# Attention and mixture of experts on one core: x scaled ahead of the scatter, values projected a step later, maxima transposed behind the product

## The chip, the cores and the metric

The kernel runs on one core of a Trainium2 chip. The metric is the time of one execution in device microseconds (us); lower is better. A core has five engines that run their own instruction streams in the order written and meet at semaphores only: TensorE (PE), VectorE (DVE), ScalarE (ACT), GpSimd (Pool), and SyncE (SP), which starts most transfers.

## The reference

One layer of a transformer on 4096 tokens of width 256, in float32: causal attention with one head of width 256, and then a mixture of 8 experts of which each token uses its best 2.

```python
x = L0_attn_in_features                                   # (1, 4096, 256)
x = x + _L0_attn_ref(_layernorm(x, axis=-1), Wq, Wk, Wv, Wo)
x = x + _L0_ffn_ref(_layernorm(x, axis=-1), Wg, W1, b1, W2, b2)

# _L0_attn_ref
Q = x @ Wq.T; K = x @ Wk.T; V = x @ Wv.T
scores = jnp.where(causal, jnp.einsum('bqd,bkd->bqk', Q, K) * scale, -jnp.inf)
out = jnp.einsum('bqk,bkd->bqd', jax.nn.softmax(scores, axis=-1), V) @ Wo.T

# _L0_ffn_ref
probs = jax.nn.softmax(jnp.einsum('bsd,de->bse', input, Wg), axis=-1)
top_vals, top_idx = jax.lax.top_k(probs, 2)
y = relu(input @ W1[e] + b1[e]) @ W2[e] + b2[e]            # for the two chosen experts e
out = sum over both of (top_val / sum of the two top_vals) * y
```

## The kernel before

**Attention.** The tokens form 16 pairs of 128-token tiles. A pair is called p when it is prepared and b when its 256 queries attend. Block b attends in b + 1 units: unit (b, 0) is the diagonal, unit (b, i) has the keys of pair i - 1. There are 136 units, and one written-out loop over steps s = 0 to 155 that each engine walks in the same order. Unit u has its scores made at step u (`scores`, 12 products on PE), and its product with the values at `PV_STEP`, five or more steps later (`weigh_values`, 9 or 12 products). In between ACT copies the scores to SBUF (`save_scores`), DVE keeps a running maximum (`running_max`) and subtracts the block's maxima (`shift`), ACT takes the exponential and a rounded high part (`exps`, `p_high`), and DVE the low part that rounding left (`p_low`). Every product is made of three with high and low parts.

**The maxima of a block.** `first(b)` and `last(b)` are the steps of a block's first and last unit. After `last(b)` PE transposes the maxima over key rows (`transpose_max`, step `last(b) + 1`), DVE reduces them to one per query (`max_of_queries`), PE transposes them back over all partitions (`spread_max`, step `last(b) + 2`), and ACT copies them out (`save_max`). `running_max` of the next block's first unit overwrites `block_max` and so waits for `max_t_ps` of that transposition.

**Preparing a pair.** At `T_STEP[p]` PE transposes the normalised x of pair p (`transpose_x`); ACT and DVE split it (`xt_high`, `xt_low`, which gives `xt_done`). `queries(p)` run at `Q_STEP[p]`, `values(p)` at `V_STEP[p]`; ACT and DVE split the values (`v_high`, `v_low`, which gives `v_done`). At the end of step `T_STEP[p]` DVE takes the statistics of pair p + 2 (`x_statistics`), Pool makes scale and bias of them (`x_scale`), and ACT applies these at the end of the next step (`normalise`).

**Routing.** Some steps after its last product a block is normalised again, its experts are chosen, and at `R_STEP[b]` PE counts its rows per expert (`rank`), DVE makes slots (`slots`), and Pool prepares rows and writes them to DRAM with four indirect transfers (`prepare_rows`, `scatter`).

**PSUM banks as locks.** `take` makes PE wait until the last user of a bank has been read. `x_bank` goes between `transpose_x` (free at `xt_done`) and `queries` (free at `q_done`). `r_bank` goes between `values` (free at `v_done`) and `rank` (free at `slots_ready`).

```python
def take(bank, free_at):
    if bank[0] is not None:
        pe.wait_ge(*bank[0])
    bank[0] = free_at
```

Within a step PE's order is values, queries, transposes of x, rank, scores, transposes of maxima, product with values. ACT's is `v_high`, `q_high`, `xt_high`, `save_max`, `p_high`, `save_scores`, `exps`, the normalisation of a block, `normalise`.

The steps that the change touches: `T_STEP` of pairs 2 to 15 is 0, 1, 3, 6, 10, 15, 21, 28, 35, 42, 49, 56, 63, 70. `Q_STEP` is 2, 4, 7, 11, 16, 22, 29, 37, 46, 56, 67, 79, 92, 106. `R_STEP` of blocks 0 to 14 is 9, 12, 16, 21, 27, 34, 42, 51, 61, 72, 84, 97, 111, 126, 142. `last(b) + 1` is 1, 3, 6, 10, 15, 21, 28, 36, 45, 55, 66, 78, 91, 105, 120, 136.

**Experts.** From about 528 us on, 71 tiles of 128 rows are read back and run through their expert, one turn of some 3.5 us each. This part is not changed.

Of the kernel before, what the change touches and what calls it, by code (L numbers as in the profile page):

```python
# [14 lines left out]
NP2 = NT // 2  # L15
# [30 lines left out]
T_STEP = (None, None, 0, 1, 3, 6, 10, 15, 21, 28, 35, 42, 49, 56, 63, 70)  # L46


def first(b):
    return b * (b + 1) // 2  # L50


def last(b):
    return first(b) + b
# [37 lines left out]

SLOT, HELD = ring_slots()
Q_STEP = [None, None] + [max(T_STEP[p] + 1, first(p - 1) + 1) for p in range(2, NP2)]
V_STEP = [None, None] + [T_STEP[p] + 1 for p in range(2, NP2)]

OUT_STEP = [PV_STEP[last(b)] + 1 for b in range(NP2 - 1)]
X2_STEP = [s + 1 for s in OUT_STEP]
# [16 lines left out]
def moe_block(nc, x, wq, wk, wv, wo, wg, w1, b1, w2, b2, out):  # L115
# [4 lines left out]
    with es:  # L120
# [171 lines left out]
        def at_step(steps, s):  # L292
            return [n for n, at_s in enumerate(steps) if at_s == s]
# [18 lines left out]
        def slot(u):  # L312
            return ring[:, SLOT[u], 0:width(u)]
# [148 lines left out]
        def _(pe):  # L462
# [14 lines left out]
# [4 lines that stand above are left out]
# [57 lines left out]
            def transpose_max(b):  # L538
                pe.wait_ge(block_max_done, b + 1)
                if b > 0:  # L540
                    pe.wait_ge(max_all_done, b)
                for j in range(2):
                    ins = nc.tensor.transpose(ps_m[:, j * P:(j + 1) * P], block_max[:, j * P:(j + 1) * P], ident[:])
                ins.then_inc(max_t_ps, 1)
# [8 lines left out]
            def weigh_values(u):  # L553
                b, i = UNITS[u]
                if i == 0:
                    pe.wait_ge(v_done, b + 1)
                    pe.wait_ge(logit_ready, b)
                pe.wait_ge(p_done, u + 1)
                for j in range(2):
                    if i == 0:  # L560
                        parts = [(2 * b, 0)] if j == 0 else [(2 * b, P), (2 * b + 1, 2 * P)]
                    else:
                        parts = [(2 * (i - 1) + a, a * 2 * P + j * P) for a in range(2)]
                    for n, (kt, col) in enumerate(parts):
                        hi, lo = p_hi[:, u % 2, col:col + P], ring_lo[:, SLOT[u], col:col + P]
                        end = i == b and n == len(parts) - 1
                        nc.tensor.matmul(ps_o[:, j], hi, v_hi[:, kt], start=i == 0 and n == 0, stop=False,  # L567
                                         skip_group_check=True)
                        nc.tensor.matmul(ps_o[:, j, 0:VL], hi, v_lo[:, kt], start=False, stop=False,  # L569
                                         skip_group_check=True)  # L570
                        ins = nc.tensor.matmul(ps_o[:, j], lo, v_hi[:, kt], start=False, stop=end,  # L571
                                               skip_group_check=True)
                ins.then_inc(pv_done, 1)
# [68 lines left out]
            for s in range(END):  # L642
                for p in at_step(V_STEP, s):
                    values(p)
                for p in at_step(Q_STEP, s):
                    queries(p)
                for p in at_step(T_STEP, s):
                    take(x_bank, (xt_done, p + 1))
                    transpose_x(p, ps_x)
                for b in at_step(R_STEP, s):  # L650
                    if b == TAB:
                        count_rows(b)
                    rank(b)
                if s == COPY_STEP:
                    spread_tables(0)
                if s < NU:
                    scores(s)
                for b in range(NP2):
                    if s == last(b) + 1:
                        transpose_max(b)  # L660
                    if s == last(b) + 2:
                        spread_max(b)
                if s in PV_AT:
                    weigh_values(PV_AT[s])
                if s == ROWS_STEP:
                    transpose_rows(0, 0, 1)
                if s == ROWS_STEP + 2:
                    transpose_rows(1, 1, 1)
# [78 lines left out]
        def _(act):  # L747
# [105 lines left out]
            for s in range(END):  # L853
                for p in at_step(V_STEP, s):
                    v_high(p)
# [72 lines left out]
        def _(dve):  # L928
# [29 lines left out]
            def running_max(u):  # L958
                b, i = UNITS[u]
                dve.wait_ge(scores_saved, u + 1)  # L960
                quarters = lambda n: slot(u)[:, n * P:n * P + 2 * P]
                if i == 0:
                    ends = ring[:, SLOT[u]].rearrange("p (k n) -> p k n", n=2 * P)[:, :, 0:P]
                    V.tensor_tensor(ends, ends, causal[:, None, :].to_broadcast([P, 2, P]), ALU.add
                                    ).then_inc(masked, 1)
                    dve.wait_ge(masked, b + 1)
                    if b > 0:
                        dve.wait_ge(max_chain, u)
                        dve.wait_ge(max_t_ps, b)
                        apart(dve)  # L970
                    ins = V.tensor_tensor(to3(block_max[:], P),
                                          to3(slot(u)[:, 0:2 * P], P), ends, ALU.max)
                else:
                    dve.wait_ge(max_chain, u)
                    so_far = block_max[:, None, :].to_broadcast([P, 2, 2 * P]) if i == 1 else pair_max[:]
                    ins = V.tensor_tensor(pair_max[:], to3(slot(u), 2 * P), so_far, ALU.max)  # L976
                ins.then_inc(max_chain, 1)
                if i == b:
                    dve.wait_ge(max_chain, u + 1)
                    if b == 0:  # L980
                        dve.sem_inc(block_max_done, 1)
                    else:
                        apart(dve)
                        V.tensor_tensor(block_max[:], pair_max[:, 0], pair_max[:, 1], ALU.max).then_inc(block_max_done, 1)

            def max_of_queries(b):
                dve.wait_ge(max_t_ps, b + 1)
                V.tensor_reduce(q_max[:], to3(ps_m[:, 0:2 * P], P), AX.X, ALU.max).then_inc(q_max_done, 1)
# [200 lines left out]
            for s in range(END):  # L1189
                for b in at_step(OUT_STEP, s):  # L1190
                    attention_out(b)
                    x1_statistics(b)
                for p in at_step(V_STEP, s):
                    v_low(p)
                for p in at_step(Q_STEP, s):
                    q_low(p)
                for p in at_step(T_STEP, s):
                    xt_low(p, ps_x)
                for b in at_step(L_STEP, s):
                    choose(b)  # L1200
                for b in at_step(R_STEP, s):
                    slots(b)
                    if b == TAB:
                        first_table()
                if s == COPY_STEP:
                    copy_tables(0)
                for b in range(NP2):
                    if s == last(b) + 1:
                        max_of_queries(b)
                u = unit_ahead(s, LOW_AHEAD)  # L1210
                if u is not None:
                    p_low(u)
                u = unit_ahead(s, SUB_AHEAD)
                if u is not None:
                    shift(u)
                if s < NU:
                    running_max(s)
                for p in at_step(T_STEP, s):
                    if p + 2 < NP2:
                        x_statistics(p + 2)  # L1220
                for e in at_step(W1_STEP, s - W1_WAIT):
                    w1_low(e)
                for e in at_step(W2_STEP[:EARLY_W2], s - 1):
                    w2_low(e)
                if s == ROWS_STEP:
                    fx_low(0, 0)
                if s == ROWS_STEP + 2:
                    fx_low(1, 1)
# [98 lines left out]
        def _(pool):  # L1327
# [113 lines left out]
            for s in range(END):  # L1441
                for b in at_step(OUT_STEP, s):
                    x1_scale(b)
                for b in at_step(L_STEP, s):
                    masks(b)
                for b in at_step(R_STEP, s):
                    prepare_rows(b)
                    scatter(b)
                for p in at_step(T_STEP, s):
                    if p + 2 < NP2:  # L1450
                        x_scale(p + 2)

            pool.wait_ge(tab_ready, 1)

# [50 lines left out]
```

## Time and profile before

| what | value |
|---|---|
| median of three runs | 798.36 us (794.72 to 799.64) |
| the profiled execution | 796.24 us, of which 794.5 us between its first and last instruction |
| granted TensorE clock over the span | 0.974 of full speed |
| PE, DVE, ACT, Pool busy | 93%, 71%, 52%, 37% of the span |

The profile records one execution. A row of the timeline gives the start from the span's first instruction, the length, engine, line, operation and names; `x2` says that so many alike follow each other, and what stands in brackets is how long the engine sat idle before, and what ended that. A line of the view of waits gives who waited for what: us in total, times, longest us. Names in rows differ from the code's in a few places: `ring_lo` as an input beside `xt_hi` is the weight of the values, `wa_hi` that of the queries, `ps` any PSUM bank.

### The profile page before, as it was taken

The numbers are of one execution on the slowest core, as the hardware profiler recorded it, in microseconds if no ns is written. First come the engines' busy times: TensorE is split into PE (matmuls) and PEld (weight loads), VectorE is DVE, ScalarE is ACT, GpSimd is POOL, SyncE is SP. The second block draws the span as 40 slices with busy tenths as digits, with TensorE's granted clock in tenths as the row PEclk, the third lists the DMA queues.
The fourth block names the chain that finished last, engine by engine and source line by source line (L and its number), as shares of the span: only waits on it lengthen the run. The fifth ranks groups of instructions, "written<-read, shape, count | busy, mean of one in ns | idle before, by whom it ended". The sixth has DMA issues, their size and how long they took to land.

```text
span 794.5 us, 18239 instructions
## 1 busy us (share of the span) xinstructions
PE 737.1 (93%) x5534; PEld 700.3 (88%) x5535; DVE 563.7 (71%) x1429; ACT 415.9 (52%) x837; POOL 295.6 (37%) x448
## 2 busy tenths in 40 slices
PE   6888898999798999999999996988999999999994
PEld 5878898999798999999999996867989899888994
DVE  3577687777677686858687798796766666666663
ACT  4446565665566565656565676663433333334332
POOL 6125555445142322404031220403554444444443
PEclk9999899999999999999999999899999999999998
DMA  6111121212101000101010333852566545445443
GB/s 203 50 28 54 54 68 55 68 41 68 41 28 41 28 27 29 34 21 42 14 31 24 85 129 93 281 173 36 80 130 102 74 73 80 76 73 75 73 74 40
DMA packets 46122, 55.53 MB, mean 70 GB/s; under 512 B 4832, under 2 KB 41440, under 8 KB 45792
## 3 DMA queue, kind: packets, MB, share of 16 engines
q1 hardware_dynamic: 31664, 35.17, 15.2%
q0 software_dynamic: 13568, 18.90, 14.0%
q8 instruction: 40, 0.66, 0.3%
q10 hardware_dynamic: 816, 0.53, 0.2%
q14 instruction: 34, 0.28, 0.1%
HBM read 30.43 MB, written 24.15 MB: 69 GB/s over the span
## 4 chain that ended last, share of the span: by engine, by line
PE 72%; DVE 14%; issue 5%; ACT 3%; POOL 2%; DMA 1%; DVEq 1%; POOLq 0%; ACTq 0%
PE ps L469 45%; PE ps L567 7%; PE ps L571 6%; PE ps L569 6%; PE ps L691 4%; PE ps L535 2%; DVE pair_max L976 2%; DVE x L1019 2%; DVE ring L1002 2%; DVE ring_lo L932 2%; POOL xg_rows L1438 1%; DVE stat L1030 1%; DVE w_lo L932 1%; DMA wg_sb<-in_L_ffn_Wg 1%; ACT p_hi L791 1%
## 5 line engine op out<-in xcount | busy, mean ns | idle before, releaser
L567 PE MATMUL ps<-v_hi,p_hi 128*128 128x266 f32 x528 | 159.3, 302 | 14.5 <-DVE ring_lo L932 13.5
L1461 POOL DMA_INDIRECT out<-y_sb,xf x71 | 110.7, 1559 | 157.9 <-ACT y_sb L900 94.1
L469 PE MATMUL ps<-q_hi,xt_hi 128*128 128x256 f32 (+1 forms) x544 | 155.7, 286 | 0.5 <-ACT ring L775 0.5
L469 PE MATMUL ps<-q_lo,xt_hi 128*128 128x256 f32 (+1 forms) x544 | 154.2, 283 | 0.0
L469 PE MATMUL ps<-q_hi,xt_lo 128*128 128x256 f32 (+1 forms) x544 | 153.9, 283 | 0.0
L571 PE MATMUL ps<-v_hi,ring_lo 128*128 128x266 f32 x528 | 153.6, 291 | 0.0
L569 PE MATMUL ps<-v_lo,p_hi 128*128 128x264 f32 x528 | 152.8, 289 | 0.0
L932 DVE TENSOR_TENSOR ring_lo<-ring,p_hi 128x512 fp32r<-128x512 f32 (+1 forms) x136 | 91.0, 669 | 49.7 <-ACT p_hi L791 49.5
L567 PEld LDWEIGHTS ps<-v_hi,p_hi 128*128 128x128 f32 x528 | 102.0, 193 | 20.4 <-issue 10.9
L775 ACT COPY ring<-ps 128x512 f32<-128x512 f32 (+1 forms) x136 | 78.1, 574 | 68.5 <-PE ps L469 68.5
L469 PEld LDWEIGHTS ps<-q_hi,xt_hi 128*128 128x128 f32 x544 | 104.3, 192 | 0.8 <-ACT ring L775 0.7
L469 PEld LDWEIGHTS ps<-q_lo,xt_hi 128*128 128x128 f32 x544 | 104.5, 192 | 0.0
L469 PEld LDWEIGHTS ps<-q_hi,xt_lo 128*128 128x128 f32 x544 | 104.5, 192 | 0.0
L569 PEld LDWEIGHTS ps<-v_lo,p_hi 128*128 128x128 f32 x528 | 103.0, 195 | 0.0
L571 PEld LDWEIGHTS ps<-v_hi,ring_lo 128*128 128x128 f32 x528 | 102.4, 194 | 0.0
L891 ACT ACTIVATE ht_hi<-ps 128x512 fp32r<-128x512 f32 x71 | 42.5, 599 | 108.0 <-PE ps L691 106.3
L791 ACT CAST p_hi<-ring 128x512 fp32r<-128x512 f32 (+1 forms) x136 | 82.6, 607 | 24.0 <-PE ps L571 22.9
L469 PE MATMUL ps<-w_hi,ht_hi 128*128 x284 | 85.7, 302 | 2.8 <-DVE w_lo L932 2.8
L785 ACT ACTIVATE ring<-ring 128x512 f32<-128x512 f32 (+1 forms) x136 | 84.5, 621 | 6.4 <-DVE ring L1002 5.0
L1438 POOL DMA_INDIRECT xg_rows<-rows,slot_i x64 | 72.8, 1138 | 27.4 <-issue 14.3
L1002 DVE TENSOR_TENSOR ring<-ring,max_all 128x512 f32<-128x512 f32 x120 | 82.1, 684 | 0.0
L1398 POOL TENSOR_SCALAR x_var<-mv 128x2 f32<-128x2 f32 x16 | 5.1, 321 | 205.2 <-DVE mv L1036 205.0
(211 smaller groups left out, 1679.0 us busy)
## 6 DMA issues: line engine op xcount, KB each, us to landing
xf<-xg_rows SPq DMA_DIRECT2D x71, 130.0 KB, 2.5
w_lo<-in_L_ffn_W SPq DMA_DIRECT2D x16, 512.0 KB, 4.0
x_res<-in_L_attn_in_features SPq DMA_DIRECT2D x16, 256.0 KB, 2.9
out<-x SPq DMA_DIRECT2D x16, 256.0 KB, 2.2
ring<-in_L_attn_in_features SPq DMA_DIRECT2D x8, 256.0 KB, 2.8
b_sb<-in_L_ffn_b SPq DMA_DIRECT2D x1, 2048.0 KB, 9.2
x_early<-in_L_attn_in_features SPq DMA_DIRECT2D x6, 256.0 KB, 6.5
out<-y_sb,xf POOLq DMA_INDIRECT x71, 3.8
```

The costliest lines, as they stand in the source:

```text
L469: ins = nc.tensor.matmul(dst, a, b, start=start and k == 0, stop=stop and k == n - 1, skip_group_check=not check)
L567: nc.tensor.matmul(ps_o[:, j], hi, v_hi[:, kt], start=i == 0 and n == 0, stop=False, skip_group_check=True)
L569: nc.tensor.matmul(ps_o[:, j, 0:VL], hi, v_lo[:, kt], start=False, stop=False, skip_group_check=True)
L571: ins = nc.tensor.matmul(ps_o[:, j], lo, v_hi[:, kt], start=False, stop=end, skip_group_check=True)
L775: copy(slot(u), ps_s[:, u % 2, 0:width(u)]).then_inc(scores_saved, 1)
L785: nc.scalar.activation(slot(u), slot(u), ACT.Exp, scale=SCALE).then_inc(exp_done, 1)
L791: copy(p_hi[:, u % 2, 0:width(u)], slot(u)).then_inc(p_hi_done, 1)
L891: nc.scalar.activation(ht_hi[:, u % 2].rearrange("p c n -> p (c n)"), f_h[:, u % 2], ACT.Relu).then_inc(ht_hi_done, 1)
L932: return V.tensor_tensor(dst, src, high.bitcast(F32), ALU.subtract)
L1002: ins = V.tensor_tensor(to3(slot(u), 2 * P), to3(slot(u), 2 * P), m, ALU.subtract)
L1438: G.indirect_dma_start(out=xg, out_offset=bass.IndirectOffsetOnAxis(ap=slot_i[:, j, c:c + 1].bitcast(U32), axis=0), in_=rows[:, j, :], in_ ...
L1461: G.indirect_dma_start(out=out, out_offset=bass.IndirectOffsetOnAxis(ap=xf[:, u, C_TOK:C_TOK + 1].bitcast(U32), axis=0), in_=y_sb[:, u], i ...
```

## The change

Three parts. (1) `values(p)`, with `v_high` and `v_low`, runs two steps behind `transpose_x(p)` where it ran one behind. (2) On PE `transpose_max` goes behind the step's product with values, and on DVE `max_of_queries` goes behind the step's `running_max`; `spread_max` stays. (3) On Pool `x_scale` goes ahead of `prepare_rows` and `scatter` of the same step. With (1), `V_STEP` becomes 2, 3, 5, 8, 12, 17, 23, 30, 37, 44, 51, 58, 65, 72.

```diff
-V_STEP = [None, None] + [T_STEP[p] + 1 for p in range(2, NP2)]
+V_STEP = [None, None] + [T_STEP[p] + 2 for p in range(2, NP2)]
...
                 for b in range(NP2):
-                    if s == last(b) + 1:
-                        transpose_max(b)
                     if s == last(b) + 2:
                         spread_max(b)
                 if s in PV_AT:
                     weigh_values(PV_AT[s])
+                for b in range(NP2):
+                    if s == last(b) + 1:
+                        transpose_max(b)
...
-                for b in range(NP2):
-                    if s == last(b) + 1:
-                        max_of_queries(b)
                 u = unit_ahead(s, LOW_AHEAD)
                 if u is not None:
                     p_low(u)
...
                 if s < NU:
                     running_max(s)
+                for b in range(NP2):
+                    if s == last(b) + 1:
+                        max_of_queries(b)
...
+                for p in at_step(T_STEP, s):
+                    if p + 2 < NP2:
+                        x_scale(p + 2)
                 for b in at_step(R_STEP, s):
                     prepare_rows(b)
                     scatter(b)
-                for p in at_step(T_STEP, s):
-                    if p + 2 < NP2:
-                        x_scale(p + 2)
```

## Rows read from the trace of the kernel before

**Rows 1.** The page: span, and busy time of the engines.
```profile
span 794.5 us, 18239 instructions
...
PE 737.1 (93%) x5534; PEld 700.3 (88%) x5535; DVE 563.7 (71%) x1429; ACT 415.9 (52%) x837; POOL 295.6 (37%) x448
```

**Rows 2.** View of waits, whole span: total us, times, longest us.
```profile
ACT ring L753 <- POOL x_bias L1371: 13.6, 6, 4.4
...
PE ps L543 <- DVE block_max L984: 10.1, 5, 3.9
...
PE ps L469 <- DVE xt_lo L932: 6.7, 6, 2.4
...
PE ps L486 <- DVE q_lo L932: 1.4, 1, 1.4
```

**Rows 3.** Timeline, steps 42 to 45, all engines.
```profile
191.40 0.25 DVE L943 BATCH_NORM_AGGREGATE mv<-stat 128x2 f32<-128x6 f32 x2
191.76 1.10 POOL L1438 DMA_INDIRECT xg_rows<-rows,slot_i  x1 [0.79 <-POOL rows L1429]
...
198.30 0.20 POOL L1371 TENSOR_TENSOR x_bias<-x_bias,x_rstd 128x2 f32<-128x2 f32 x1
198.53 1.09 ACT L753 ACTIVATE ring<-ring,x_bias,x_rstd 128x256 f32<-128x256 f32 x2 [4.40 <-POOL x_bias L1371]
...
202.64 0.44 PE L543 MATMUL ps<-ident,block_max 128*128 128x128 f32 x2 [3.94 <-DVE block_max L984]
```

**Rows 4.** Windows: stretch, length, engines' busy us, granted clock, DMA share, GB/s.
```profile
130.80:134.40 3.60, 3.56 (x19) 3.59 (x20) 3.35 (x14) 2.25 (x6) 2.77 (x5) 0.59 0.24 67
202.60:206.00 3.40, 3.36 (x17) 3.36 (x18) 1.78 (x4) 0.10 (x1) 0.00 (x0) 0.58 0.03 7
240.90:244.00 3.10, 3.09 (x26) 3.09 (x27) 0.69 (x1) 1.33 (x3) 0.00 (x0) 1.00 0.26 85
```

**Rows 5.** Timeline, steps 22 to 25, and PE's first product of block 6.
```profile
125.58 1.09 ACT L753 ACTIVATE ring<-ring,x_bias,x_rstd 128x256 f32<-128x256 f32 x2 [3.33 <-POOL x_bias L1371]
...
130.84 0.36 PE L567 MATMUL ps<-v_hi,p_hi 128*128 128x266 f32 x1 [1.97 <-DVE ring_lo L932]
...
155.28 0.37 PE L567 MATMUL ps<-v_hi,p_hi 128*128 128x266 f32 x1 [0.24 <-DVE ring_lo L932]
```

**Rows 6.** Timeline, step 29: values, the queries behind them, their low part.
```profile
143.04 0.41 PE L469 MATMUL ps<-ring_lo,xt_hi 128*128 128x272 f32 x2
...
144.54 0.28 PE L469 MATMUL ps<-xt_hi,wa_hi 128*128 128x256 f32 x1
...
145.68 0.71 DVE L932 TENSOR_TENSOR v_lo<-ps,v_hi 128x528 fp32r<-128x528 f32 x1 [0.99 <-ACT v_hi L765]
```

**Rows 7.** Timeline, steps 49 to 51, all engines.
```profile
220.49 0.61 ACT L765 CAST v_hi<-ps 128x528 fp32r<-128x528 f32 x1
...
222.10 0.25 DVE L943 BATCH_NORM_AGGREGATE mv<-stat 128x2 f32<-128x6 f32 x2
...
223.09 0.17 PE L579 MATMUL ps<-mask,upper 128*128 128x16 bf16 x1
...
224.76 0.22 POOL L1371 TENSOR_TENSOR x_bias<-x_bias,x_rstd 128x2 f32<-128x2 f32 x1
225.01 1.09 ACT L753 ACTIVATE ring<-ring,x_bias,x_rstd 128x256 f32<-128x256 f32 x2 [2.28 <-POOL x_bias L1371]
```

**Rows 8.** Timeline of ACT: two more normalisations that waited for Pool.
```profile
79.38 1.09 ACT L753 ACTIVATE ring<-ring,x_bias,x_rstd 128x256 f32<-128x256 f32 x2 [0.66 <-POOL x_bias L1371]
...
172.81 1.10 ACT L753 ACTIVATE ring<-ring,x_bias,x_rstd 128x256 f32<-128x256 f32 x2 [2.20 <-POOL x_bias L1371]
```

**Rows 9.** Timeline of PE: the longest wait of values, step 7.
```profile
53.44 0.60 PE L469 MATMUL ps<-ring_lo,xt_hi 128*128 128x272 f32 x1 [2.38 <-DVE xt_lo L932]
```

**Rows 10.** Timeline of PE: the last block's maxima, steps 136 and 137.
```profile
485.39 0.44 PE L543 MATMUL ps<-ident,block_max 128*128 128x128 f32 x2 [1.38 <-DVE block_max L984]
...
487.15 0.38 PE L549 MATMUL ps<-ident,q_max 128*128 128x128 f32 x2
```

## The prediction

> **What bounds the kernel now.** I read the page first, then the view of waits, then the timeline around each long wait, then windows for the clock. PE is busy 93% of the span [rows 1], so a change pays only where it closes a hole in PE's stream, and costs where it opens one. The view of waits names the holes that the three parts aim at [rows 2]: the transposes of maxima wait 10.1 us for DVE's `block_max`, products wait 6.7 us for `xt_low`, and ACT's `normalise` waits 13.6 us for Pool's scale. These totals are no price yet; what ended each wait in its own stage decides.
>
> **A hole costs more than its length.** Behind the wait of 3.94 us the granted clock is 0.58 over 3.4 us [rows 3, 4], which is mostly the lower level, 1.2 GHz. PE loses (1 - 0.58) x 3.4 = 1.4 us there. Behind a wait of 1.97 us it is 0.59 over 3.6 us, 1.5 us lost [rows 4, 5]. Behind a wait of 1.4 us, which ended at 240.9, it stays at 1.00 [rows 2, 4]. So a hole of 2 us or more costs 1.4 us on top; for one between 1.4 and 2 us I keep 0 to 1.4 us.
>
> **Part 3, Pool's scale ahead of the scatter.** `T_STEP` and `R_STEP` share steps 21 and 42 only, so only two scatters are passed. At step 42 the statistics of pair 13 are there at 191.65 (191.40 + 0.25), but Pool has started four transfers and comes to the scale behind them; it ends at 198.50, ACT stands 4.40 us in front of `normalise`, and the exponentials, the running maximum and PE's transposition behind it wait in turn, PE for 3.94 us [rows 3]. The scale alone is five small operations, 1.8 us from the last transfer's end, so with the change it ends by 193.6, before ACT reaches it (198.53 - 4.40 = 194.13). The chain goes, and no other wait is late there: gain 3.94 + 1.4 = 5.3 us. At step 21 it is the same: ACT waits 3.33 us until 125.58, and PE's first product of the next block starts 1.97 us late and then runs at the low clock [rows 4, 5]. Where `normalise` does not wait, the same product of block 6 waits 0.24 us [rows 5]. Gain 1.97 + 1.5 - 0.24 = 3.2 us. The price: each scatter starts as much later as Pool waits for the statistics and scales, some 4 us. It hangs on nothing near: the next work on Pool's queue comes with the next block, and the slots that a scatter frees are filled two blocks on. I take 0; SP's queue is not passed.
>
> **Part 2, maxima behind the product.** The product needs only `p_low`, made a step before, so PE works 1.5 us where it waited. Of the 10.1 us, 3.94 is counted above. In the first hundred microseconds DVE and ACT are the late ones, and PE, having run its product early, meets the same engines at the next operation; I count 0 there (below). At the end, step 136, PE waits 1.38 us; now the last block's maxima are transposed at about the same time, since `block_max` sets it, but `spread_max` follows at once and not 1.76 us later behind a product [rows 10]. DVE's reduction between takes some of that: gain 0.7 us, by estimate, between 0 and 1.38. The added wait: on DVE the second half of `running_max` of a block's first unit waits for transposes that come 1.5 us later, and behind it stand `max_of_queries`, `x_statistics` and the next step's `p_low`. PE waits for that at `spread_max`, but has a unit's scores, mostly queries as well, to run first: 1.4 to 2.9 us against two short DVE operations. I count 0; it is a rival below.
>
> **Part 1, values two steps behind.** It removes little. At step `T_STEP + 1` the queries of the pair before follow the values for pairs 3 to 9, and they share `x_bank` with the transposition, so `take` makes them wait for the same `xt_low`. The 2.38 us in front of the values [rows 9] stand in front of the queries now. For pair 2 the next transposition inherits the wait. What is left is two waits of 0.4 us at steps 50 and 71, which the product behind them inherits, since its `p_low` is not ready earlier.
>
> What it adds is at `r_bank`. `V_STEP` and `R_STEP` shared step 16 before, where queries stood between; with the change they share 12, 51 and 72, with nothing between. PE runs the values and stands in front of `rank` until `v_high` and `v_low` are through, and the scores stand behind `rank`. From the first of the values to the end of `v_low` is 145.68 + 0.71 - 143.04 = 3.35 us, of which PE works 144.54 - 143.04 = 1.50 [rows 6]. **The plain price is 1.9 us of hole** each time.
>
> At step 51 it is worse. ACT takes `v_high` at the head of step 51, behind `normalise` of pair 14 at the end of step 50, and that waits for Pool until 225.01, because DVE has the statistics only at 222.35 [rows 7]. It ends at 226.10; then come two copies of logits (some 0.3), the cast (0.61) and `v_low` (0.71): `rank` cannot start before 227.7, against 223.09 now [rows 6, 7]. Hole 4.6 us, clock 1.4, sum 6.0. At the low end Pool is 0.7 us quicker and the clock holds: 3.9.
>
> At step 72 no `normalise` is left (pair 17 does not exist): 1.9 us, and 0 to 1.4 for the clock; I take 0.9, sum 2.8. At step 12 `normalise` of pair 8 ends at 80.47 behind Pool's scatter [rows 8], so `rank` comes about 2.6 us later than now. But two steps on, DVE and ACT wait for Pool anyway, which has that block's scatter to do; by my estimate 1.2 us of the delay reaches PE's next hole, and as the values stand behind that hole and not before it, the two cancel. I take 0 for all steps up to 17, with -2 to +3 as bounds.
>
> At steps 37 and 58 `v_high` stands behind a `normalise` that waits (172.81 + 1.10 [rows 8]; the other alike), and DVE, which stands in `v_low`, comes later to `p_low`: 0.6 us each, between 0 and a whole `normalise`, 1.1. I take 1.2.
>
> **The sum.** Gains 5.3 + 3.2 + 0.7 = 9.2. Losses 6.0 + 2.8 + 1.2 = 10.0. Net +0.8 us: the profiled execution, 796.24 us with 1.7 us around its span of 794.5 [rows 1], would take 797.0. It lies 2.1 us under the median of the runs, 798.36; on the median the forecast is **799 us**, no change. A measurement of this kernel can tell about 1%, 8 us, from no change.
>
> The Trainium skill speaks against the change here: TensorE: Matmul & The Clock Gate, section "HAM oscillation — how this bites in real kernels", says that a kernel whose work between idle stretches is short pays the change of clock again at each of them. The trace agrees for the holes of 1.97 and 3.94 us and not for the one of 1.4 us [rows 2 to 5]. By that rule step 72 would cost 3.3 instead of 2.8, and the sum would be +1.3.
>
> **Rivals.**
> (a) *The stall at `rank` is plain*: `normalise` of pair 14 is ready in time, so steps 51 and 72 cost 1.9 us each and no clock, and steps 37 and 58 nothing. For it: `normalise` waits on one slow chain of DVE and Pool. Against: no part of that chain is touched. -9.2 + 3.8 = -5.4: 793 us. Chance 0.17.
> (b) *The locks cost nothing*, since something hides the wait for `v_done`: -9.2, 789 us. Against: the order on PE leaves nothing between. Chance 0.06.
> (c) *Every named wait goes*: 10.1 + 6.7 us, four times the clock's 1.4, 3.2 for step 21: some 25 us, 773. Against: `x_bank`, and DVE at its limit early on. Chance 0.03.
> (d) *The chain of maxima becomes late*, the other side. If `q_max` is not ready when PE has run queries and scores, PE stands at `spread_max` at each of some 12 boundaries, for up to the 1.5 us by which the transposes move: 12 x 1.5 = 18, to 817 us. It decides from the point where DVE needs more than 1.4 us between the transposes and `q_max`; two operations of half a microsecond stand there. Chance 0.05.
> (e) *Part 3 is without effect*, because the scale, now first, stands waiting for statistics that come late, and the scatter behind it delays the next block: 9.2 less 8.5 gained, +9.3, 808 us. Against: at step 42 the statistics end at 191.65 [rows 3]. Chance 0.04.
>
> **How the numbers follow.** The forecast keeps 0.65. Its own range takes the bounds: gains up to 1 us more, step 51 at 3.9, step 72 at 1.9, steps 37 and 58 at 0, early steps -2 give -10.2 + 5.8 - 2 = -6; the upper ends (6.6, 3.3, 2.2, +3, gains 1 us less) give +7. With a microsecond or two for the scatter of runs this is 791 to 805.5, which takes in (a). Left out are (c), (d), (e) and most of (b). Faster by over 1% (under 790.4): (b) mostly, (c), a part of (a): 0.11. Slower by over 1% (over 806.3): (d), (e) mostly: 0.08. Within: 0.81.
>
> **What would show it.** Right: no wait of `normalise` behind a scatter at steps 22 and 43, and no long wait of the transposes of maxima at step 45; a hole in front of `rank` (or of its weight load) at steps 12, 51, 72, the second over 4 us, with a granted clock near 0.6 behind it; the wait for `xt_low` still there, in front of the queries. Wrong: `rank` without a hole; holes in front of `spread_max`; the wait for `xt_low` gone from the view of waits. The likeliest error is the size at step 51, since it hangs on Pool's pace, and the early steps, where all engines wait for each other in turn.

## The result and the profile after

The change takes 799.77 us (median of 20 runs, 797.88 to 803.85) against 798.01 us before (20 runs, 794.72 to 799.85). The ratio is 1.0031, with a 95% interval of 1.002 to 1.0043: some 2.5 us slower, which 20 runs tell from nothing although it is less than either kernel's own spread. (The ratio comes from all the runs; the two medians alone lie 1.8 us apart.)

The page after, which answers to [rows 1], and its view of waits, which answers to [rows 2]:

```profile
span 798.0 us, 18239 instructions
...
PE 736.8 (92%) x5534; PEld 699.6 (88%) x5535; DVE 563.9 (71%) x1429; ACT 414.9 (52%) x837; POOL 294.3 (37%) x448
...
PE ps L567 <- DVE ring_lo L933: 16.3, 26, 4.5
...
ACT ring L754 <- POOL x_bias L1372: 16.2, 6, 3.7
...
PE ps L579 <- DVE v_lo L933: 11.3, 3, 5.0
...
PE ps L469 <- DVE xt_lo L933: 3.8, 4, 2.6
```

The transposes of maxima, 10.1 us of waiting before, are no longer among PE's long waits, and a new line has come: `rank` (line 579) waits three times, 11.3 us together, for `v_low`. The waits of products for `xt_low` have fallen from 6.7 to 3.8 us, but 2.0 of the difference only changed its name (a transposition of x waits now). ACT's `normalise` waits longer than before, 16.2 against 13.6 us.

The timeline after shows the three holes, with the normalisations and `v_high` in front of the first two and `v_low` in front of the second:

```profile
79.54 1.09 ACT L754 ACTIVATE ring<-ring,x_bias,x_rstd 128x256 f32<-128x256 f32 x2 [3.75 <-POOL x_bias L1372]
80.84 0.59 ACT L766 CAST v_hi<-ps 128x528 fp32r<-128x528 f32 x1
82.31 0.17 PE L579 MATMUL ps<-mask,upper 128*128 128x16 bf16 x1 [4.95 <-DVE v_lo L933]
...
214.79 0.25 DVE L944 BATCH_NORM_AGGREGATE mv<-stat 128x2 f32<-128x6 f32 x2
...
217.84 1.09 ACT L754 ACTIVATE ring<-ring,x_bias,x_rstd 128x256 f32<-128x256 f32 x2 [3.56 <-POOL x_bias L1372]
219.14 0.59 ACT L766 CAST v_hi<-ps 128x528 fp32r<-128x528 f32 x1
219.76 0.71 DVE L933 TENSOR_TENSOR v_lo<-ps,v_hi 128x528 fp32r<-128x528 f32 x1 [2.94 <-ACT v_hi L766]
220.61 0.17 PE L579 MATMUL ps<-mask,upper 128*128 128x16 bf16 x1 [4.53 <-DVE v_lo L933]
...
295.71 0.17 PE L579 MATMUL ps<-mask,upper 128*128 128x16 bf16 x1 [1.84 <-DVE v_lo L933]
```

Read the second stretch from top to bottom: the statistics end at 215.04, Pool's scale lets `normalise` start at 217.84, `v_high` stands behind it, `v_low` behind that, and `rank` behind that. It is the chain of [rows 7], with PE now at its end. The clock behind the three holes, to be held against [rows 4]:

```profile
82.30:86.00 3.70, 3.69 (x20) 3.70 (x21) 1.15 (x6) 0.66 (x2) 1.79 (x6) 0.50 0.02 4
220.60:224.00 3.40, 3.39 (x19) 3.40 (x20) 1.71 (x6) 0.49 (x2) 1.51 (x6) 0.54 0.03 5
295.70:299.70 4.00, 3.99 (x23) 4.00 (x24) 2.18 (x7) 1.08 (x2) 2.11 (x6) 0.57 0.00 0
```

The gain came where it was looked for. Steps 42 to 45, where [rows 3] had ACT wait 4.40 and PE 3.94 us:

```profile
192.53 0.20 POOL L1372 TENSOR_TENSOR x_bias<-x_bias,x_rstd 128x2 f32<-128x2 f32 x1
...
192.76 0.60 ACT L754 ACTIVATE ring<-ring,x_bias,x_rstd 128x256 f32<-128x256 f32 x1 [1.81 <-POOL x_bias L1372]
...
194.22 1.10 POOL L1439 DMA_INDIRECT xg_rows<-rows,slot_i  x1 [0.79 <-POOL rows L1430]
...
198.37 0.38 PE L543 MATMUL ps<-ident,block_max 128*128 128x128 f32 x2
```

The scale now comes before the scatter. `normalise` still waits 1.81 us for it, but the transposes of maxima start without a wait.

**Where the time went, step by step.** The scores of a step are the same work in both kernels, so the start of a step's first scores product in both timelines says how far one is ahead. Taken where both have made the values of the same pairs:

```
step                       0       17      24      27      31      33      44      47      52      66      73      135
before, us                24.65  101.67  125.06  136.54  152.01  156.47  194.28  210.48  226.16  273.63  296.76  480.95
after, us                 25.15  102.70  126.05  133.91  149.41  154.75  192.59  203.16  225.19  273.29  300.29  484.61
after - before            +0.50   +1.03   +0.99   -2.63   -2.60   -1.73   -1.69   -7.32   -0.97   -0.34   +3.53   +3.66
```

Two steps down, by 3.6 us (24 to 27) and 5.6 us (44 to 47), are part 3. Two steps up, by 6.35 us (47 to 52) and 3.9 us (66 to 73), are `rank` at steps 51 and 72. The last product of the attention comes 3.4 us later than before, and the experts take the same time.

### The profile page after: what moved, and what is told of

Same layout as the page of the kernel before. It is cut to its first block, busy times and chain, and to the rows that moved or that the text cites. A ratio compares the mean times of both kernels' runs of the same rounds, so it can differ in the third digit from the quotient of the medians.

```text
span 798.0 us, 18239 instructions
## 1 busy us (share of the span) xinstructions
PE 736.8 (92%) x5534; PEld 699.6 (88%) x5535; DVE 563.9 (71%) x1429; ACT 414.9 (52%) x837; POOL 294.3 (37%) x448
## 4 chain that ended last, share of the span: by engine, by line
PE 67%; DVE 15%; issue 6%; POOL 5%; ACT 5%; DMA 1%; DVEq 1%; POOLq 0%; ACTq 0%
PE ps L469 42%; PE ps L567 6%; PE ps L571 6%; PE ps L569 6%; PE ps L692 4%; POOL xg_rows L1439 2%; PE ps L535 2%; DVE ring_lo L933 2%; DVE pair_max L977 2%; DVE ring L1003 2%; DVE x L1020 1%; DVE stat L1031 1%; DVE w_lo L933 1%; DMA wg_sb<-in_L_ffn_Wg 1%; ACT p_hi L792 1%
## 5 line engine op out<-in xcount | busy, mean ns | idle before, releaser
L469 PE MATMUL ps<-q_hi,xt_lo 128*128 128x256 f32 (+1 forms) x544 | 155.5, 286 | 0.0
L1439 POOL DMA_INDIRECT xg_rows<-rows,slot_i x64 | 69.9, 1092 | 27.5 <-issue 14.6
L469 PE MATMUL ps<-w_hi,ht_lo 128*128 x284 | 79.9, 281 | 0.0
```

What stands on the lines that cost most here:

```text
L469: ins = nc.tensor.matmul(dst, a, b, start=start and k == 0, stop=stop and k == n - 1, skip_group_check=not check)
L1439: G.indirect_dma_start(out=xg, out_offset=bass.IndirectOffsetOnAxis(ap=slot_i[:, j, c:c + 1].bitcast(U32), axis=0), in_=rows[:, j, :], in_ ...
```

## The experiments

The theory: the three parts open and close separate holes. Part 3 gains at steps 22 and 43; part 1 removes nothing, since `x_bank` hands its wait on, and loses at `r_bank`. Rivals: values two steps behind cost everywhere; the chain of maxima becomes late; part 2 carries the gain. Each kernel was timed in five rounds beside the kernel before on the same chip. There were three such sets, on three chips, with medians of 797.05 to 797.89 us for the kernel before, so kernels are compared by their ratios; these come from all the runs and are not quotients of the medians.

| kernel | median, us | ratio to before (95% interval) |
|---|---|---|
| part 1 alone | 811.08 | 1.0181 (1.0149 to 1.0213) |
| part 2 alone | 790.91 | 0.9924 (0.9897 to 0.9951) |
| part 3 alone | 789.76 | 0.9918 (0.9897 to 0.994) |
| parts 2 and 3 | 785.44 | 0.9871 (0.9847 to 0.9895) |
| all, three pairs' values put back | 787.05 | 0.9885 (0.9862 to 0.9907) |
| all, `rank` behind the scores | 798.77 | 1.0025 (1.0007 to 1.0043) |
| all, `normalise` a step later | 791.13 | 0.9911 (0.9881 to 0.9942) |
| all, queries a step later | 798.98 | 1.0036 (1.0015 to 1.0057) |
| parts 2 and 3, `normalise` later | 785.69 | 0.9863 (0.9835 to 0.9892) |
| the same from pair 8 on | 787.92 | 0.9874 (0.9848 to 0.9899) |

**Part 3 alone.** The kernel before with this:

```diff
+                for p in at_step(T_STEP, s):
+                    if p + 2 < NP2:
+                        x_scale(p + 2)
                 for b in at_step(R_STEP, s):
                     prepare_rows(b)
                     scatter(b)
-                for p in at_step(T_STEP, s):
-                    if p + 2 < NP2:
-                        x_scale(p + 2)
```

> Part 3 alone: Pool scales x ahead of the scatter; values and maxima stay as before. Theory (the three parts are separate holes in PE's stream): ACT's normalise no longer waits behind the scatter at steps 22 and 43, the 3.94 us wait of the transposes of maxima at step 45 goes with its low clock, and the 1.97 us wait at step 25 goes: 8.5 us faster than the kernel before, about 789.5 us. Rival (the gain at step 45 needs the maxima behind the product as well, since block_max stays late): only about 3 to 5 us faster, 793 to 795 us, with a wait of over 1 us left at step 45.

0.9918, some 6.5 us. The wait at step 45 is gone without part 2, so the rival falls:

```profile
197.11 0.44 PE L543 MATMUL ps<-ident,block_max 128*128 128x128 f32 x2
```

In its timeline steps 24 to 27 give 3.6 us and steps 44 to 47 5.5, together 9.1. The timed gain is smaller, and its interval, 0.6 to 1.03%, ends at 8.2 us, so a part of what the one execution shows is not in the median. (In that execution the span itself is only 5.8 us shorter, 788.7 against 794.5: its first scores start 3.0 us later and its first turns of the experts take 1.5 us more, neither of which part 3 touches.)

**Part 2 alone and parts 2 and 3.** The two hunks on PE and DVE, without and with the hunk on Pool.

> Part 2 alone: transposes of maxima behind the product, the rest as before. Theory (as the two kernels without part 1 differ by 4 us in their profiles, 3.4 of them at steps 10 to 16): these 3.5 us come here too, and at step 45 the product of 1.5 us runs inside the 3.94 us wait: 5 to 6 us faster than before, about 792 us. Rival (part 2 pays only behind part 3): 797 to 798 us.

> Parts 2 and 3 without part 1: values stay one step behind the transposes. Theory: part 2 is worth 0 to 1 us beside part 3 (the last block's chain, by 0.6), so 788 to 789.5 us, 9 us faster than before, and no wait of spread_max for q_max over 0.5 us at any boundary. Rival (the chain of maxima becomes late when it starts 1.5 us later): slower than part 3 alone by up to 1.5 us at each of 12 boundaries, up to 807 us. Rival (part 2 is the main gain, since the view of waits gave block_max 10.1 us): 3 us or more faster than part 3 alone, 786 us or less.

Part 2 alone: 0.9924, 6 us faster, as expected from the pair run before it. With part 3: 0.9871, 10.3 us faster, 785.4 us, the fastest together with the variant below. The theory of the second expectation missed: beside part 3, part 2 is worth some 4 us and not 0 to 1. The first rival falls, since the maxima do not become late. The number of the second rival came (786 us or less); its reason, that part 2 is the main gain, did not, since alone the two parts give about as much, 6.1 and 6.5 us. `spread_max` waits for `q_max` in one place over 0.3 us, in the last block:

```profile
475.53 0.43 PE L549 MATMUL ps<-ident,q_max 128*128 128x128 f32 x2 [0.52 <-DVE q_max L989]
```

Where do the 4 us come from? Against part 3 alone, part 2 gains 2.2 us at steps 10 to 11 and 3.6 us at steps 15 to 16, the places of two waits for `block_max`, and gives 2.6 us back between them. In the kernel before:

```profile
69.65 0.44 PE L543 MATMUL ps<-ident,block_max 128*128 128x128 f32 x2 [2.68 <-DVE block_max L984]
...
89.61 0.44 PE L543 MATMUL ps<-ident,block_max 128*128 128x128 f32 x2 [1.54 <-DVE block_max L984]
```

It is not idle time that was saved. These are the stretches from the scores of step 8 to those of step 17, in the kernel before, with part 3 alone, with parts 2 and 3, and with all three parts:

```profile
60.54:101.67 41.13, 35.43 (x261) 34.39 (x260) 29.44 (x94) 23.27 (x53) 22.07 (x50) 0.88 0.17 53
62.59:103.76 41.17, 35.37 (x261) 34.38 (x260) 29.45 (x94) 23.27 (x53) 22.08 (x50) 0.88 0.17 53
61.97:99.97 38.00, 32.25 (x262) 30.62 (x260) 29.27 (x94) 23.19 (x53) 22.50 (x51) 1.00 0.18 57
60.53:102.70 42.17, 34.69 (x262) 33.03 (x260) 29.08 (x94) 22.64 (x51) 21.62 (x47) 0.92 0.17 51
```

The first number behind the length is PE's busy time, and 0.88, 0.88, 1.00, 0.92 are the granted clocks. PE is idle 5.80 us with part 3 alone (41.17 - 35.37) and 5.75 us with part 2 added (38.00 - 32.25): the waits came back in front of other operations, the longest with 1.96 us in front of a product. But the same products take 3.1 us less, because the clock no longer falls. In the kernel before it was 0.56 over the 3.4 us behind the first wait, and 0.63 and 0.51 in two stretches behind the second (89.6 to 93.0 and 93.4 to 97.4); with part 2, with and without part 3, it stays at 1.00. Why these waits leave it alone, no run here shows.

Alone, part 2 also gains 1.4 us at steps 24 to 27 and 1.2 us at steps 44 to 46, where part 3 removes the waits; so the two together (10.3) give less than their sum (6.1 + 6.5).

**Part 1 alone.**

```diff
-V_STEP = [None, None] + [T_STEP[p] + 1 for p in range(2, NP2)]
+V_STEP = [None, None] + [T_STEP[p] + 2 for p in range(2, NP2)]
```

> Part 1 alone: values two steps behind, the scatter ahead of x's scale and the maxima ahead of the product as before. Theory: it removes none of the long waits (the wait for xt_low stands in front of the queries) and adds the holes in front of rank, 6.3 us at step 51 and 3.9 at step 72; at steps 22 and 43 the late normalise now holds up v_high as well. 10 to 13 us slower than before, about 809 us. Rival (part 1 removes waits that part 3 alone leaves, and is paid only in company): within 3 us of before, 798 us.

1.0181, 14 us slower, a little more than expected: it is not paid in company, it only costs. Its timeline has the same holes in front of `rank`, and the wait of the maxima at step 45 has grown from 3.94 to 5.21 us:

```profile
82.63 0.17 PE L579 MATMUL ps<-mask,upper 128*128 128x16 bf16 x1 [3.69 <-DVE v_lo L932]
...
206.17 0.69 PE L543 MATMUL ps<-ident,block_max 128*128 128x128 f32 x2 [5.21 <-DVE block_max L984]
...
232.10 0.17 PE L579 MATMUL ps<-mask,upper 128*128 128x16 bf16 x1 [4.53 <-DVE v_lo L932]
...
306.89 0.17 PE L579 MATMUL ps<-mask,upper 128*128 128x16 bf16 x1 [1.84 <-DVE v_lo L932]
```

**The lock alone.** All three parts, but no values share a step with `rank`:

```diff
-V_STEP = [None, None] + [T_STEP[p] + 2 for p in range(2, NP2)]
+V_STEP = [None, None] + [T_STEP[p] + (1 if p in (6, 12, 15) else 2) for p in range(2, NP2)]
```

> All three parts, but pairs 6, 12 and 15 keep their values one step behind the transposes (steps 11, 50, 71), so no values share a step with rank. Theory (the loss is the lock of the bank between values and rank at steps 12, 51 and 72): rank waits for v_low nowhere over 0.3 us; the 6.3 us of step 51 and 3.9 of step 72 come back: about 790 us, 10 us faster than the change. Rival (values two steps behind cost wherever they are, through ACT and DVE): three of 14 pairs are put back, so at most a quarter of the loss returns, 798 us or more.

787.05 us, 0.9885, against 1.0031 for the change: putting back 3 of 14 pairs returns 11.6 us. `rank` has no wait for `v_low` left in its view of waits; at step 12 it waits 1.46 us for Pool's `cums` instead. The other 11 pairs cost about 1 us at most (0.9885 against 0.9871; the intervals overlap), and in the profile the waits of the products at steps 32 and 59, 1.11 and 0.83 us, have stayed. This settles the rival that values cost wherever they stand.

**`rank` behind the scores.**

```diff
-                for b in at_step(R_STEP, s):
-                    if b == TAB:
-                        count_rows(b)
-                    rank(b)
...
                 if s < NU:
                     scores(s)
+                for b in at_step(R_STEP, s):
+                    if b == TAB:
+                        count_rows(b)
+                    rank(b)
```

> All three parts, and rank goes behind the scores of its step on PE. Theory (the hole in front of rank is a fixed time from the values to v_low): the scores, 1.43 us, run inside it. The hole at step 72 shrinks from 1.9 to about 0.5 us and its low clock goes (2.5 to 3 us back), that at step 51 from 4.5 to 3.1 us (1.4 back), that at step 12 by 1.4, of which little reaches the end: about 796 us, 4 us faster than the change. Rival (v_low comes later when the scores stand ahead of rank, since ACT and DVE take the scores first): holes as before, 800 us.

The holes at steps 51 and 72 shrank as expected, to 3.07 and 0.41 us, but the time hardly did: 1.0025 against 1.0031.

```profile
155.18 0.45 PE L567 MATMUL ps<-v_hi,p_hi 128*128 128x266 f32 x1 [1.90 <-DVE ring_lo L933]
...
222.98 0.17 PE L579 MATMUL ps<-mask,upper 128*128 128x16 bf16 x1 [3.07 <-DVE v_lo L933]
...
296.62 0.17 PE L579 MATMUL ps<-mask,upper 128*128 128x16 bf16 x1 [0.41 <-DVE v_lo L933]
```

By the starts of the scores, the gains at steps 51 and 72 came, 1.4 and 3.0 us. The expectation of 4 us was missed because most of that was lost elsewhere: 1.1 us up to step 17; 1.6 us at step 32, where the product waits 1.90 instead of 1.11 us and then runs at a clock of 0.51 over 3.4 us; 0.6 us at step 127, where the product waits 1.14 instead of 0.55 us. One profile does not tell whether these belong to the kernel or to the execution (last section).

**`normalise` a step later.**

```diff
-                for p in at_step(T_STEP, s - 1):
+                for p in at_step(T_STEP, s - 2):
                     if p + 2 < NP2:
                         normalise(p + 2)
```

> All three parts, and ACT applies scale and bias of pair p + 2 a step later, so behind v_high of pair p and not ahead of it. Theory (the 4.5 us hole at step 51 and the 4.95 us at step 12 are long because v_high queues behind a normalise that waits for Pool; the rest is the plain 1.9 us): both holes shrink to about 1.9 us, step 72 stays at 1.8; the 1.1 us wait of the product at step 32 goes back to 0.25. About 2.6 + 0.9 us back, and at step 12 little: 796 us, 3.5 to 4 us faster than the change. Rival (v_high is late for another reason, as PE's own values or ACT's other work): hole at step 51 over 4 us, 800 us.

All three holes are now the plain one, to a hundredth:

```profile
77.31 0.17 PE L579 MATMUL ps<-mask,upper 128*128 128x16 bf16 x1 [1.84 <-DVE v_lo L933]
...
212.95 0.17 PE L579 MATMUL ps<-mask,upper 128*128 128x16 bf16 x1 [1.84 <-DVE v_lo L933]
...
287.07 0.17 PE L579 MATMUL ps<-mask,upper 128*128 128x16 bf16 x1 [1.84 <-DVE v_lo L933]
```

So it was the `normalise` ahead of `v_high` that made two of them long. The gain is more than twice the expected one: 0.9911 against 1.0031, some 9.6 us. Of 8.7 us by which the scores of step 135 start earlier than in the change, 4.1 are there at step 17. Beside part 2, the long hole at step 12 had not been absorbed; it had cost what part 2 had gained.

**Queries a step later.**

```diff
-Q_STEP = [None, None] + [max(T_STEP[p] + 1, first(p - 1) + 1) for p in range(2, NP2)]
+Q_STEP = [None, None] + [max(T_STEP[p] + 1, first(p - 1) + (2 if p in (3, 4, 6, 7, 8) else 1)) for p in range(2, NP2)]
```

> All three parts, and the queries of pairs 3, 4, 6, 7 and 8 a step later too (steps 5, 8, 17, 23, 30), so they no longer take the bank of the transposition a step after it. Theory (the wait for xt_low moved from the values to the queries through that bank, and early on DVE and ACT are the limit): the waits of queries for xt_low at steps 4 and 7, 0.65 and 2.6 us, go from the view, but PE meets DVE or ACT at the next operation; the scores of step 13 come at most 1 us earlier and the whole is 0 to 1.5 us faster than the change, 799 us. Rival (the waits are PE's own loss): 3 to 5 us faster, 795 us.

1.0036, no faster. The waits of queries for `xt_low` at steps 4 and 7 are gone, and at step 7 the next operation waits as long:

```profile
54.75 0.43 PE L549 MATMUL ps<-ident,q_max 128*128 128x128 f32 x2 [2.72 <-DVE q_max L989]
```

In the change it was the queries:

```profile
53.26 0.35 PE L469 MATMUL ps<-xt_hi,wa_hi 128*128 128x256 f32 x1 [2.61 <-DVE xt_lo L933]
```

At these steps DVE is late, and it does not matter which of PE's operations meets it.

**A faster version?** Parts 2 and 3, with `normalise` later for all pairs, and from pair 8 on only.

> Parts 2 and 3 with normalise a step later on ACT, which no longer holds up the copies of queries and maxima in the step behind a transposition. If the holes at steps 13 to 16 in the kernel of parts 2 and 3 (1.96 us before a product, 1.2 before values) come from ACT waiting for Pool in normalise, 1 to 4 us faster than it, 782 to 785 us; if they come from the normalisation of a block (x2) that waits for the scatter, no change, 785.5 us.

> Parts 2 and 3, with normalise a step later from pair 8 on only. With all pairs late, early transpositions waited 2.0 us for normalise (step 3) and values 3.4 us at step 16, while the product's 1.96 us wait at step 14 was gone. Theory: pairs 4 to 7 must be early, pairs from 8 on are better late: the waits at steps 3 and 14 are both gone, that of values at step 16 stays under 2.5; 1.5 to 3.5 us faster than parts 2 and 3 alone, 783 us. Rival (the wait at step 16 grows by what step 14 gives back): no change, 785.5 us.

Neither can be told apart from parts 2 and 3 (0.9863 and 0.9874 against 0.9871). With all pairs later, the first expectation's "no change" came, but not for the reason given there: the wait of 1.96 us at step 14 did go with the later `normalise`, and a transposition of x now waits 2.02 us at step 3 and the values 3.41 us at step 16. The second expectation fell to its rival. The wait at step 14 is gone and comes back at step 16, where values waited 1.18 us with parts 2 and 3 alone:

```profile
92.38 0.82 PE L469 MATMUL ps<-ring_lo,xt_hi 128*128 128x272 f32 x2 [3.41 <-DVE xt_lo L936]
```

Behind this wait the granted clock is 0.50 over 3.4 us; behind the 1.96 us that it replaces it was 1.00.

The version to keep is parts 2 and 3 without part 1, 785.4 us, 1.3% under the kernel before.

## Why the prediction came out as it did

The forecast was no change, 799 us, as a sum of gains and losses of 9 to 10 us each; measured are +0.31% and, in the profile, gains of some 9.9 and losses of some 11.7 us, nearly all at the steps named. Point by point:

- **The price of a hole**: right where the sum uses it for steps 21, 42 and 51, and not a rule. The kernel of parts 2 and 3 has a hole of 2.37 us at step 7 and one of 1.96 us at step 14 with a clock of 1.00 behind both; in the kernel before it was 0.56 and 0.59 behind 2.38 and 1.97 us.
- **Part 3**: right at both steps. Forecast 5.3 and 3.2 us, measured 5.6 and 3.6. At step 42 the prediction had the scale ready before ACT came, which it was not: it took 2.6 us (190.12 to 192.73) where 1.8 was taken, and `normalise` waits 1.81 us. PE did not wait for that. The price of 0 for the later scatter holds: no wait of PE for it has appeared.
- **Part 1 removes little**: right. The 2.38 us in front of the values [rows 9] stand as 2.61 us in front of the queries.
- **The plain hole at `rank`**: forecast 1.9, measured 1.84 three times when nothing else was in the way.
- **Step 51**: right, with its chain; forecast 4.6 us of hole and 6.0 in all, measured 4.53 and 6.35.
- **Step 72**: right in kind and too small in size. The hole is 1.84 us, but the clock behind it is 0.57 over 4.0 us, where 0.9 us was taken between 0 and 1.4: 1.7 us lost by that stretch ((1 - 0.57) x 4.0), 1.5 by the scores and the product behind the hole, which take 4.50 us instead of 3.00. And the product of step 71 waits 0.72 where the values had waited 0.36. The step starts give 3.9 against 2.8. The prediction also gave 3.3, by the Trainium skill (TensorE: Matmul & The Clock Gate, section "HAM oscillation — how this bites in real kernels"). In that section's own case each wait is longer than the work between two waits, so 3.3 is the prediction's use of it for a short hole between long stretches of work. It was nearer at this step, but the trace of the kernel with the later `normalise`, where one such hole is followed by a clock of 1.00, does not bear it out as a rule.
- **Steps 37 and 58**: 1.2 us forecast; measured 0 at step 37, 0.9 at step 32, which was not named, and 0.6 at 59. The sum is right and one place is not. With `normalise` later the wait at step 32 is gone, so the mechanism is the one named.
- **Steps up to 17**: taken as 0 between -2 and +3, measured +0.5. That it came out near 0 is luck: two errors of over 4 us cancel. Part 2 was counted as 0 in the first hundred microseconds, since PE would meet the same engines again. For the idle time that is right (5.80 and 5.75 us); the failing step of "I count 0 there" is that it left out the clock behind the waits for `block_max`, although the prediction has a price for such waits. Counted from the first scores, parts 2 and 3 are 4.3 us ahead of the kernel before at step 17. The delay at step 12 was thought to be mostly absorbed. Alone it is: part 1 alone starts the scores of step 17 only 1.7 us later. Beside part 2 it costs 4.9 us, since between steps 8 and 17 the clock falls again (1.00 to 0.92) and PE is idle 1.7 us longer. These figures come from single profiles: part 3 alone, which changes nothing up to step 20, differs from the kernel before by 0.9 us there. The argument that DVE limits these steps holds for queries and values, as the kernel with later queries shows.
- **The last block**: 0.7 forecast, 0.7 measured at the product of step 138; 0.5 of it is lost again by the product of step 143.
- **The range**: its lower end adds up to -6.4 and not to -6, which leaves 791 as it is.

The rivals: (a) would need 1.9 us at step 51, which took the later `normalise`; (b) and (c) fall with the 11.3 us of `rank`; (d) falls, since `spread_max` waits for `q_max` twice in the whole span, 0.5 us each; (e) falls with part 3 alone.

## What to carry to other kernels

Before moving an operation, list every lock that it takes and every step at which it then meets another user of that lock: here a shift by one step removed a wait that another user of the first bank inherited, and put the operation beside `rank` on the second bank three times. A queue that is walked in order makes two things dependent that share no data (`v_high` behind `normalise`), so the price of a lock is that of the slowest thing queued ahead of its release. When a change of several parts comes out at zero, time the parts: here two gained 10 us and the third lost them. And where a wait has moved, compare PE's busy time as well as its idle time: the early gain of part 2 was all in the clock.

## What the runs showed that was not expected

The same hole of 1.84 us in front of `rank` costs differently from place to place. In the kernel with the later `normalise` the granted clock over the 3.4 us behind the three is 1.00, 0.59 and 0.74:

```profile
77.30:80.70 3.40, 3.39 (x30) 3.40 (x31) 1.91 (x7) 1.59 (x4) 1.82 (x8) 1.00 0.02 5
212.90:216.30 3.40, 3.35 (x20) 3.38 (x21) 1.82 (x7) 0.72 (x2) 1.49 (x5) 0.59 0.02 5
287.00:290.40 3.40, 3.33 (x23) 3.36 (x24) 2.41 (x7) 1.11 (x2) 1.48 (x5) 0.74 0.00 0
```

The third stretch ends too early to show the whole price. There the clock falls later, and stays low up to 292:

```profile
288.00:289.00 1.00, 1.00 (x9) 1.00 (x9) 1.00 (x2) 0.10 (x1) 0.84 (x2) 0.82 0.00 0
289.00:292.00 3.00, 3.00 (x16) 3.00 (x15) 0.87 (x2) 1.41 (x3) 1.90 (x6) 0.50 0.00 0
292.00:293.00 1.00, 1.00 (x10) 1.00 (x10) 0.74 (x2) 0.23 (x1) 0.81 (x1) 0.98 0.37 133
```

By the starts of the scores, step 12 takes 3.02 us (3.00 in the kernel before), step 51 takes 4.52 (2.99), and steps 72 and 73 take 7.40 (5.90). So on top of its length a hole of 1.84 us cost nothing once and 1.5 us twice. Ahead of the second and third PE had waited 0.7 us a few microseconds earlier, in front of a product; ahead of the first it had waited 0.5 us in front of `spread_max`. No row here tells beforehand which it will be.

Parts of the program that no kernel changed differ between single executions by as much as the effects in question: the first scores start between 24.6 and 27.7 us in the twelve profiles, and the first six turns of the experts take 24.7 us in seven of them and 26.2 in five. A single profile is therefore good for places and sizes of waits, and only the timed rounds for the sum.
